# Paired half-height maximum products, widened key gathers and row-tiled linear attention in a two-layer perceiver

### Which function is being tuned?

```python
# cross-attention: 128 queries, 2048 keys, 16 heads of 8
q = layernorm(x) @ Wq.T + bq ; k = ctx @ Wk.T + bk ; v = ctx @ Wv.T + bv
x = x + softmax(q_h @ k_h.T / sqrt(8)) @ v_h  (all heads) @ Wo.T + bo
# linear attention: 128 tokens, 16 heads of 8, decay per head and token
A_h = causal(phi(q_h) @ phi(k_h).T)            # decay folded into phi(q), phi(k)
o_h = (A_h @ v_h) / (A_h @ 1 + 1e-6)
x = x + o @ Wo.T + bo  (normalised)
```

### Which lines change?

Six slots of 8 rows make a stack of 48 rows for one head; the even head of a pair stands in partitions 0 to 47, the odd one in 80 to 127, and the rows between are zeroed, with the maximum in rows 64 and 65. A maximum product contracts 64 rows, and the two heads of a pair are issued one after the other, on the lower and the upper half of the rows, into two banks that one reduction reads. The score product contracts all 128 rows. Each key part is written to DRAM once for every slot that uses it (six copies instead of three), and the gathers take 48 rows each. The first group's keys no longer go directly from SBUF to SBUF. The order of a projection's output dimensions is changed to match. The split of the queries moves from VectorE to GpSimd, the value bias from VectorE's eviction to a one-row product on TensorE, and that eviction to ScalarE. Maximum products come every second step of the loop, all products that nobody reads are gone. Linear attention multiplies 32 rows at a time, places outputs already transposed by four 32-column products, and divides there; a transposition and a copy go.

```diff
-PARTS_Q = (1, 2, 1, 2, 3, 1)
-PARTS_K = (1, 1, 2, 2, 1, 3)
-STACK = 16 * len(PARTS_Q)
+SLOTS = 6
+SLOTS_Q = {1: slice(1, 6, 2), 2: slice(0, 5, 4), 3: slice(2, 3)}
+SLOTS_K = {1: slice(0, 3), 2: slice(3, 5), 3: slice(5, 6)}
+STACK = 8 * SLOTS
+ODD = P - STACK
+MAXROW = 64
...
-        Qm = {n: work[:, 256 * (n - 1):256 * n].bitcast(BF16).rearrange("p (hh q) -> p hh q", hh=2) for n in (1, 2, 3)}
-        q_dram = nc.dram_tensor("q_parts_dram", (3, P, 512), BF16).ap()
-        k_dram = nc.dram_tensor("k_parts_dram", (3, P, B * SK), BF16).ap()
+        Kzero = arena[:, :].rearrange("p (pair b k) -> p pair b k", pair=8, b=B)
+        Qpart = {n: work[:, P * (n - 1):P * n].bitcast(BF16) for n in (1, 2, 3)}
+        q_dram = nc.dram_tensor("q_parts_dram", (SLOTS, P, B * P), BF16).ap()
+        k_dram = nc.dram_tensor("k_parts_dram", (SLOTS, P, B * SK), BF16).ap()
...
-            sp.dma_start(Kst[STACK:STACK + 2, :, :],
-                         ins["ones"][:, None, :].to_broadcast([2, 8, 4096])).then_inc(s["in_ones"], 16)
-
-
-            def q_part(part):
-                return Qm[part].rearrange("p hh q -> p (hh q)")
-
-            def gather(dst, scratch, part, pairs, cols):
-                return sp.dma_start(dst, scratch[part - 1].rearrange("(pair s) n -> s pair n", s=16)[:, pairs, cols])
+
+            def write_keys(first, last):
+
+                for done in ("k1_done", "k2_done", "k3_done"):
+                    sp.wait_ge(s[done], last)
+                cols = slice(512 * first, 512 * last)
+                for part, slots in SLOTS_K.items():
+                    to = k_dram[slots, :, cols].rearrange("s p k -> p s k")
+                    sp.dma_start(to, Kpart[part][:, None, cols].to_broadcast(list(to.shape))).then_inc(s["k_out"], 16)
+
+            by_head = "s (d pair hh) n -> hh (s d) pair n"
+
+            def rows(hh):
+
+                return slice(ODD * hh, ODD * hh + STACK)
+
+            def gather_keys(first, last, b, n):
+
+                keys = slice(SK * b, SK * (b + 1))
+                sp.dma_start(Kst[MAXROW:MAXROW + 2, first:last, keys],
+                             ins["ones"][:, None, 0:SK].to_broadcast([2, last - first, SK])).then_inc(kst_in[n], 16)
+                for hh in range(2):
+                    sp.dma_start(Kst[rows(hh), first:last, keys],
+                                 k_dram.rearrange(by_head, d=8, hh=2)[hh, :, first:last, keys]).then_inc(kst_in[n], 16)
 
             sp.wait_ge(s["q_parts"], 1)
-            for part in (1, 2, 3):
-                sp.dma_start(q_dram[part - 1], q_part(part)).then_inc(s["q_out"], 16)
-            for pair in (0, 1):
-                for r, part in enumerate(PARTS_Q):
-                    sp.dma_start(Qst[16 * r:16 * r + 16, pair, :, :, :].rearrange("p hh b q -> p (hh b q)"),
-                                 q_part(part)[16 * pair:16 * pair + 16]).then_inc(kst_in[0], 16)
-            sp.wait_ge(s["k2_done"], 4)
-            sp.wait_ge(s["k3_done"], 4)
-            sp.wait_ge(s["k1_done"], 4)
-            for pair in (0, 1):
-                for r, part in enumerate(PARTS_K):
-                    sp.dma_start(Kst[16 * r:16 * r + 16, pair, 0:SK], Kpart[part][16 * pair:16 * pair + 16, 0:SK]
-                                 ).then_inc(kst_in[0], 16)
-            for b in range(B):
-                keys = slice(SK * b, SK * (b + 1))
-                if b == 1:
-                    sp.wait_ge(s["k2_done"], 8)
-                    sp.wait_ge(s["k3_done"], 8)
-                    sp.wait_ge(s["k1_done"], 8)
-                for part in (1, 2, 3):
-                    sp.dma_start(k_dram[part - 1][:, keys], Kpart[part][:, keys]).then_inc(s["k_out"], 16)
-                if b == 0:
-                    sp.wait_ge(s["q_out"], 16 * 3)
-                    for r, part in enumerate(PARTS_Q):
-                        gather(Qst[16 * r:16 * r + 16, 2:8, :, :, :].rearrange("p pair hh b q -> p pair (hh b q)"),
-                               q_dram, part, slice(2, 8), slice(0, 512)).then_inc(kst_in[1], 16)
-                sp.wait_ge(s["k_out"], 16 * 3 * (b + 1))
-                for first, last, n in ((2, 4, 1), (4, 8, 2)) if b == 0 else ((0, 4, 3), (4, 8, 4)):
-                    for r, part in enumerate(PARTS_K):
-                        gather(Kst[16 * r:16 * r + 16, first:last, keys], k_dram, part, slice(first, last), keys
-                               ).then_inc(kst_in[n], 16)
+            for part, slots in SLOTS_Q.items():
+                to = q_dram[slots].rearrange("s p n -> p s n")
+                sp.dma_start(to, Qpart[part][:, None, :].to_broadcast(list(to.shape))).then_inc(s["q_out"], 16)
+            write_keys(0, 1)
+            sp.wait_ge(s["pool_set"], 2)
+            sp.wait_ge(s["q_out"], 16 * 3)
+            for hh in range(2):
+                sp.dma_start(Qst[rows(hh), :, hh, :, :].rearrange("r pair b q -> r pair (b q)"),
+                             q_dram.rearrange(by_head, d=8, hh=2)[hh]).then_inc(kst_in[0], 16)
+            for c in range(1, 4):
+                write_keys(c, c + 1)
+            sp.wait_ge(s["k_zero"], 1)
+            sp.wait_ge(s["k_out"], 16 * 12)
+            gather_keys(0, 2, 0, 0)
+            sp.wait_ge(s["pool_set"], 3)
+            gather_keys(2, 4, 0, 1)
+            write_keys(4, 8)
+            sp.wait_ge(s["pool_set"], 4)
+            gather_keys(4, 8, 0, 2)
+            sp.wait_ge(s["pool_set"], 5)
+            sp.wait_ge(s["k_out"], 16 * 15)
+            gather_keys(0, 4, 1, 3)
+            gather_keys(4, 8, 1, 4)
...
             pool.memset(V0[:, 0:B * KT * 144].rearrange("p (n e) -> p n e", e=9)[:, :, 8:9], 1.0
-                        ).then_inc(s["vones_done"], 1)
+                        ).then_inc(s["pool_set"], 1)
+            pool.memset(Qst[:, :, :, :, :].rearrange("p a h b q -> p (a h b q)").bitcast(F32), 0.0
+                        ).then_inc(s["pool_set"], 1)
+            psteps = Count(pool, "pool_steps")
+            plink = psteps.link
+            Q0, R0 = Qf[:, 0, :], Qf[:, 1, :]
+            pool.wait_ge(s["q_ready"], 1)
+            plink(pool.tensor_copy(Qpart[1], Q0))
+            plink(pool.tensor_tensor(R0, Q0, Qpart[1], ALU.subtract))
+            plink(pool.tensor_copy(Qpart[2], R0))
+            pool.tensor_tensor(Qpart[3], R0, Qpart[2], ALU.subtract).then_inc(s["q_parts"], 1)
             for c in range(8):
 
                 pool.wait_ge(s["k2_done"], c + 1)
                 pool.tensor_tensor(Kpart[3][:, 512 * c:512 * (c + 1)], Kres[:, c % 2, :],
                                    Kpart[2][:, 512 * c:512 * (c + 1)], ALU.subtract).then_inc(s["k3_done"], 1)
-
-
-
-            psteps = Count(pool, "pool_steps")
-            plink = psteps.link
+            for pairs, b in ((slice(2, 4), 0), (slice(4, 8), 0), (slice(0, 8), 1)):
+                pool.memset(Kzero[:, pairs, b, :], 0.0).then_inc(s["pool_set"], 1)
...
-                if c >= 2:
-                    pe.wait_ge(s["k1_done"], c - 1)
-                    pe.wait_ge(s["kres_done"], c - 1)
-                pe.matmul(banks[:, c % 2, :], wx0[:, WX0["k"]], ctxT[:, 512 * c:512 * (c + 1)], start=True, stop=True
+                if c >= 4:
+                    pe.wait_ge(s["k1_done"], c - 3)
+                    pe.wait_ge(s["kres_done"], c - 3)
+                pe.matmul(banks[:, c % 4, :], wx0[:, WX0["k"]], ctxT[:, 512 * c:512 * (c + 1)], start=True, stop=True
                           ).then_inc(s["k_psum"], 1)
             for c in range(8):
                 if c >= 2:
                     pe.wait_ge(s["v_done"], c - 1)
                 for i in range(4):
                     k = 4 * c + i
-                    m = pe.matmul(banks[:, 4 + c % 2, P * i:P * (i + 1)], ctxT[:, P * k:P * (k + 1)], wx0[:, WX0["v"]],
-                                  start=True, stop=True)
+                    pe.matmul(banks[:, 4 + c % 2, P * i:P * (i + 1)], ctxT[:, P * k:P * (k + 1)], wx0[:, WX0["v"]],
+                              start=True, stop=False)
+                    m = pe.matmul(banks[:, 4 + c % 2, P * i:P * (i + 1)], cst[0:1, C["causal"]], wx0[0:1, WX0["bv"]],
+                                  start=False, stop=True)
                 m.then_inc(s["v_psum"], 1)
 
-            def max_score(n):
-
-                g, r = divmod(n, 16)
+            def max_scores(m):
+
+                g, r = divmod(m, 8)
                 b, hg = divmod(g, 4)
-                j, c = divmod(r, 4)
-                half, h = n // 2, 4 * hg + j
+                i, c = divmod(r, 4)
+                pair = 2 * hg + i
                 if r == 0:
-                    which, count = ((0, 24), (1, 12), (2, 6), (2, 6), (3, 6), (3, 6), (4, 6), (4, 6))[g]
+                    which, count = ((0, 5), (1, 3), (2, 3), (2, 3), (3, 3), (3, 3), (4, 3), (4, 3))[g]
                     pe.wait_ge(kst_in[which], 16 * count)
-                if n % 2 == 0 and half >= 2:
-                    pe.wait_ge(s["max_read"], half - 1)
```

(183 more changed lines are left out.)

9 lines of the change are left out of this document (4 added, 5 removed).

### What does the profiler show before the change?

The page is one execution under the profiler, slowest core; times in us unless marked ns, Lnnn a source line. Parts: engine busy times, 40 slices in busy tenths (PEclk is TensorE's granted clock), DMA queues, the critical chain, the costliest instruction groups (busy, mean ns, idle before and its releaser), DMA issues.

```text
span 611.2 us, 11394 instructions
## 1 busy us (share of the span) xinstructions
PE 409.3 (67%) x4730; PEld 250.2 (41%) x4730; DVE 423.8 (69%) x883; ACT 184.8 (30%) x344; POOL 177.0 (29%) x217
## 2 busy tenths in 40 slices
PE   4889989999945932386881871768738758513655
PEld 1534434444312811155671441545525526403552
DVE  5776767777147267443898468689898898985755
ACT  2204656666710010143874252212201111200101
POOL 1500002000000000000799546932765495043000
PEclk9999999999975755598995555555755555555667
DMA  6399990000080000000000000000000000000000
GB/s 221 68 222 179 128 188 2 2 2 1 2 339 4 1 0 1 1 1 0 2 4 1 1 1 1 2 1 2 2 1 2 2 1 1 2 0 1 1 0 9
DMA packets 6965, 21.38 MB, mean 35 GB/s; under 512 B 1266, under 2 KB 3058, under 8 KB 6514
## 3 DMA queue, kind: packets, MB, share of 16 engines
q1 hardware_dynamic: 6914, 20.66, 14.3%
HBM read 16.00 MB, written 3.67 MB: 32 GB/s over the span
## 4 chain that ended last, share of the span: by engine, by line
PE 46%; DVE 39%; POOL 5%; issue 4%; ACT 4%; DMA 0%; POOLq 0%; DVEq 0%; ACTq 0%
PE banks L656 7%; PE banks L642 7%; DVE Qf L1663 5%; PE banks L617 4%; DVE u1T L1648 3%; DVE wqk L1666 3%; PE banks L1012 3%; PE banks L997 3%; PE banks L987 2%; PE banks L877 2%; PE banks L975 2%; PE banks L750 2%; DVE arena L1657 2%; PE banks L743 2%; DVE OT L1744 2%
## 5 line engine op out<-in xcount | busy, mean ns | idle before, releaser
L1069 ACT ACTIVATE PT<-banks 128x512 f32<-128x512 f32 x128 | 76.5, 598 | 67.4 <-PE banks L642 65.9
L1324 DVE TENSOR_REDUCE mx<-banks 128x1 f32<-128x1024 f32 x64 | 77.1, 1223 | 27.8 <-PE banks L617 27.6
L466 POOL TENSOR_TENSOR ctxT<-arena 128x256 f32<-128x256 f32 x16 | 11.5, 730 | 196.6 <-ACT arena L1130 195.9
L656 PE MATMUL banks<-PT,arena 128*32 128x128 f32 x1024 | 55.2, 284 | 1.9 <-ACT PT L1069 1.7
L642 PE MATMUL banks<-Qst,arena 98*128 98x256 bf16 x256 | 50.1, 277 | 4.0 <-DVE Qst L1338 4.0
L617 PE MATMUL banks<-arena,Qst 96*128 96x512 bf16 x128 | 46.2, 381 | 1.3 <-DVE arena L1316 0.8
L656 PEld LDWEIGHTS banks<-PT,arena 128*32 128x32 f32 x1024 | 21.5, 108 | 38.9 <-issue 34.6
L965 PE MATMUL banks<-cst,early 128*128 128x128 f32 x28 | 7.8, 433 | 44.0 <-DVE early L1657 44.0
L1012 PE MATMUL banks<-arena,cst 128*128 128x224 f32 (+1 forms) x64 | 17.3, 450 | 28.9 <-POOL arena L311 22.0
L1570 DVE SCALAR_TENSOR_TENSOR arena<-banks,wa1s,arena 128x254 f32<-128x254 f32 (+2 forms) x72 | 30.7, 474 | 4.1 <-ACT arena L1159 3.2
L286 POOL TENSOR_TENSOR arena<-arena 128x256 f32<-128x256 f32 (+2 forms) x23 | 29.5, 1305 | 0.0
(11 more groups left out here) (368 smaller groups left out, 948.5 us busy)
## 6 DMA issues: line engine op xcount, KB each, us to landing
arena<-k_parts_dram SPq DMA_DIRECT2D x18, 256.0 KB, 12.9
k_parts_dram<-arena SPq DMA_DIRECT2D x6, 512.0 KB, 10.8
ctxT<-ctxT_dram SPq DMA_DIRECT2D x4, 512.0 KB, 7.5
arena<-ctx_dram SPq DMA_DIRECT2D x1, 2048.0 KB, 7.8
arena<-w_a_dram SPq DMA_DIRECT2D x1, 2048.0 KB, 12.4
PT<-w_a_dram SPq DMA_DIRECT2D x1, 1024.0 KB, 14.4
arena<-arena SPq DMA_DIRECT2D x12, 64.0 KB, 2.4
arena<-k_parts_dram SPq DMA_DIRECT2D x6, 128.0 KB, 4.6
```

Source lines behind the costliest of these rows:

```text
L656: m = pe.matmul(banks[32 * j:32 * (j + 1), 6, 0:P], V0[:, v:v + 32], PT[:, n % 4, P * j:P * (j + 1)], start=(k == 0), stop=(k == KT - 1))
L1069: act.activation(PT[:, n % 4, :], banks[:, 4 + n % 2, :], ACT.Exp).then_inc(s["probs"], 1)
L1324: dve.tensor_reduce(mx[:, m // 8, m % 8:m % 8 + 1], banks[:, 2 * (m % 2):2 * (m % 2) + 2, :], mybir.AxisListType.XY, ALU.max).then_inc(s[" ...
```

### What were the times without the change?

| what | value |
|---|---|
| time before, two runs | 614.01 and 633.82 us, median 623.92 us |
| the profiled execution's own time | 613.04 us |
| its span | 611.2 us |
| TensorE busy | 409.3 us (67%) |
| VectorE busy | 423.8 us (69%) |
| ScalarE busy | 184.8 us (30%) |
| GpSimd busy | 177.0 us (29%) |
| 0 to 50 us: PE / DVE busy, granted clock, DMA share | 37.15 / 34.88 us, 0.97, 0.71 |
| 50 to 100 us | 46.61 / 34.71 us, 1.00, 0.78 |
| 100 to 150 us | 48.28 / 36.62 us, 1.00, 0.01 |
| 200 to 240 us | 19.99 / 21.73 us, 0.57, 0.00 |

### What happened to the run time?

The kernel now needs 0.78% more time.

The changed kernel took 616.31 us (median of 23 runs, 614.34 to 617.43); the kernel before 636.1 us (median of 22 runs, 605.40 to 674.81). The kernel before was disturbed in many of its executions and the changed one in none, so the medians can't be set side by side; on undisturbed runs the ratio is 1.0078, 95% interval [1.0051, 1.0106]. The change made the kernel slower by 0.8%, where the prediction had given 0.76 to faster by over 2% and 0.20 to within 2%. The profiled execution took 617.19 us, its span is 615.4 us.

What follows compares the result with a forecast made beforehand. The prediction took TensorE to set the pace in cross-attention. A net 9 us gained there and 8 us in linear attention, later stages unchanged, gave 613 - 17 = 596 us, with a range of 583 to 610 us.

Steps and rivals of the forecast that it cites:

- the term for the start: Start of cross-attention: keys through DRAM and one-row bias products put the first maximum reduction 3 to 8 us later.
- The rival named in the prediction: First three groups: key traffic through DRAM starves TensorE, its clock falls; 20 us lost against 15 gained, about 618 us.
- the unread products: Cross-attention, between first steps and steady part: removing the products nobody reads gives back 3 to 5 us.
- 52 us for 9.4 MB: Queue traffic before the third group's maxima, at 180 GB/s; may hold TensorE up by a few us more.
- The loop: Cross-attention steps: paired half-height products cut 0.90 to 0.79 us, about 10.5 us over 96 steps; about 18 us together.
- Linear attention: Stage after cross-attention: 8 us gained, with the shorter query spread and the transposition gone.
- The first term: Linear attention's scores: shrink to the pace of the eight masks, about 5 us, partly under the other batch entry's products.
- The second: Linear attention's output products: grow in number, 12 to 14 us at the low clock, against 10.93 us before.

### Why was the prediction wrong?

**Main cause.** The change adds the value bias by 32 one-row products, each behind one of the 32 value products (128 rows, float32). Together the two kinds kept TensorE from 17.3 to 60.2 us, and the first maximum reduction waited for them. Leaving the bias products out brought the kernel from 616.3 to 588.2 us; letting them contract 128 rows instead of one, with their number unchanged, to 587.4 us; adding them alone to the old kernel took its span from 607.9 to 638.7 us on one chip. Without them the change would have been a gain of 3.6% (ratio 0.9643 [0.9588, 0.9698]), and with the bias still added, as 128-row products, no less (587.4 us).

**The step that failed** is the term for the start. The prediction put the first maximum reduction 3 to 8 us later, for the keys' way through DRAM and the longer value projection together. It came 28.6 us later (at 61.5 instead of 32.9 us). With the bias products left out, or contracting 128 rows, it came only 1.3 or 0.7 us later, and TensorE waited for the keys, so the keys' way costs about that much; the rest is the projection. What was missed has two parts.

First, every product came behind one of the other kind, so the contraction changed between one row and 128 rows each time: a value and a bias product took 0.83 us at the full clock, against 0.44 us when both contract 128 rows. That is about 0.2 us for a change. The Trainium skill (TensorEngine Tiling (Array Packing), Tiling Modes) says that changing the tiling mode drains TensorE. The price of 0.2 us is in keeping with that, but the trace shows the price alone and not the drain.

Second, the granted clock fell from its upper level (0.97 from 17 to 22 us) to 0.50 from about 22 us on and stayed there to the end of the projection, so that the pair took 1.44 us. TensorE was busy for all of the 5 us before it fell, so the fall is not one of idleness as the profile counts it. The Trainium skill (TensorE: Matmul & The Clock Gate, Part 1: The HAM clock gate) has the gate follow how busy TensorE has been. Here a TensorE that the profile shows busy for 17.00 of 17.00 us held the low level, so a busy share near 1 in the profile is no promise of the full clock.

Both parts are shown: with one one-row product of 512 columns for four value products, a quarter of the changes was left, four value products with their bias took 2.14 us at the full clock where they had taken 3.3, and the clock still fell to 0.50 (602.8 us). With 128-row products it stayed at 1.00. How the 28 us divide is an estimate: 32 pairs of 0.83 us at the full clock take 26.6 us and would have ended near 44 us, so about 16 us are the low clock's and about 12 us the changes'. Why the clock fell stays open in part. Frequent changes of form are not enough: in the changed kernel's cross-attention loop, products of three forms (64 rows by 128 columns, 128 by 32, 128 by 128) follow each other every 0.32 to 0.36 us, and the clock is 1.00 from 100 to 125 us. One-row products with nothing between them, or products of a few rows, were not tried.

**The rival named in the prediction** was that the key traffic would starve TensorE and its clock would fall for want of the unread products, at 618 us. The time was close to that by luck; the reason was another. Without the bias products the third group's keys held TensorE up by 0.82 us. The prediction had counted 52 us for 9.4 MB, from about 14 us on, at 180 GB/s (the five busy slices near the start of the kernel before average 188). In the kernel without the bias products the third group's keys let TensorE go on at 58.0 us, 44 us after 14; in the changed kernel two slices show 262 and 289 GB/s. Whether the wider gathers or the larger writes raised the rate was not tried. Thirty of the unread products put back raised the clock from 0.60 to 1.00 in the stretch from 33 to 50 us and left the span where it was (585.3 against 585.6 us), while the first eight reductions took the same 9.14 us, 1.14 us each, with them and without. The 16 others stood in the chain of waits of the kernel before for 3.46 us, so removing those may well have paid what was forecast for the unread products, 3 to 5 us; no run tried it.

**The loop.** Forecast was 0.79 us for a step instead of 0.90, worth 10.5 us, and about 18 us in all with the unread products gone and the reductions hidden. A step took 0.84 us, and the stretch from the first score to the last weighted values shrank by 9.4 us: 3.6 us in the first group of steps and 5.8 us in the seven others. The pair of half-height products does run side by side in part, but it takes 0.32 us where the forecast used the 0.22 of one product. With the same products at full height, one after the other at 0.43 us for a pair, the kernel took 594.4 us instead of 588.2, so half height is worth 6.2 us and not 10.5. The mechanism was right and its size was not.

**Linear attention.** Forecast was a gain of 8 us: scores and masks in about 5 us instead of 9.99, and 12 to 14 us for the output products instead of 10.93. From the last weighted values to the output projection the kernel gained 13.4 us (46.9 to 33.5). The first term was right: scores and masks took 4.70 us before the first output product. The second was mis-sized: the 128 records of the output products, in four column groups, took 5.84 us in all, less than half of the forecast, at a granted clock of 0.61. The two give 5.3 and 5.1 us of the 13.4. This was read from the two traces only and not tried by a run.

### What carries over to other kernels?

A product that adds a bias by contracting one row is not a small product. Between full-height ones it cost its columns, about 0.2 us for the change on each side, and the full clock for everything around it. Where the bias stands in all partitions, it can be given all 128 rows (identity times the bias), which took the kernel from 616.3 to 587.4 us; grouping it, one product for four value products, got back only about half (602.8 us). Price such a product by what TensorE does around it. When one change brings several gains and one new kind of product, look first at the new kind: here two gains of 9 and 13 us were outweighed by a line that seemed to move work to a less busy engine.

### What did the runs show of the hardware?

- TensorE can be busy without a gap and at the 1.2 GHz level: 17.00 of 17.00 us at a granted clock of 0.50, while it alternated one-row and 128-row float32 products. The clock was 1.00 from 14 to 33 us, with the projection in it, where all contracted 128 rows.
- A change between one-row and 128-row products cost about 0.2 us at the full clock (0.83 against 0.44 us for a pair with two changes).
- At the full clock a one-row float32 product of 512 columns took 1.05 us and four 128-row ones of 128 columns 1.09 us: the fewer rows brought no time back.
- Two 64-row bfloat16 products of 512 columns, on the upper and lower rows between full-height products, took 0.32 us together. At full height the pair took 0.43 us, and two steps with such a pair 1.79 us instead of 1.68.
